# Turning the normalised x with a crossbar DMA instead of TensorE

## The edit

`xhat` is split into fp16 halves in token layout (`x16`, high on ScalarE and low on VectorE, both now from SBUF), one slot earlier than before. SyncE then issues one transposing DMA per sequence, 128 by 1024 fp16, which writes both halves into `xT`. The TensorE transposes of x and the bank `ps_xT` are gone. The x ring has four tiles that are free after `xhat`; the residual x is loaded a second time into `xres`, beside the gate. The pipeline begins at slot -5, the weights' loads come before slot -3, and the store of a sequence is issued in the slot after the one before.

```diff
-        xin = sb("xin", [P, 8, D])
+        xin = sb("xin", [P, 4, D])
+        xres = sb("xres", [P, 4, D])
-        xT_hi = sb("xT_hi", [P, 2, KC, 2 * P], F16)
-        xT_lo = sb("xT_lo", [P, 2, KC, 2 * P], F16)
+        x16 = sb("x16", [P, 2, 2, D], F16)
+        xT = sb("xT", [P, 2, 2 * KC, 2 * P], F16)
-        FIRST, LAST = -4, B + 3
+        FIRST, LAST = -5, B + 3
...
                     if older(b, 4):
-                        sp.wait_ge(o2_rdy, b - 3)
+                        sp.wait_ge(o3_rdy, b - 3)
                     else:
                         sp.wait_ge(emb_ps, 2)
                     sp.dma_start(gate[:, (r - 2) % 4, :], cond[b].partition_broadcast(P)).then_inc(gate_in[(r - 2) % 4], 16)
-                b = seq(i, r, -4)
+                    sp.dma_start(xres[:, (r - 2) % 4, :], x[b]).then_inc(xres_in[(r - 2) % 4], 16)
+                b = seq(i, r, -5)
                 if live(b):
-                    if older(b, 8):
-                        sp.wait_ge(o3_rdy, b - 7)
-                    sp.dma_start(xin[:, (r + 4) % 8, :], x[b]).then_inc(x_in[(r + 4) % 8], 16)
-                b = seq(i, r, 4)
+                    if older(b, 4):
+                        sp.wait_ge(xhat_rdy, b - 3)
+                    sp.dma_start(xin[:, (r + 5) % 4, :], x[b]).then_inc(x_in[(r + 5) % 4], 16)
+                b = seq(i, r, 5)
                 if live(b):
                     sp.wait_ge(o3_rdy, b + 1)
...
-            slots(sp, one, {-2: load_weights, -1: load_biases, 0: load_rest})
+                b = seq(i, r, -3)
+                if live(b):
+                    pp, h = pair_half(r, -3)
+                    sp.wait_ge(xl_rdy, b + 1)
+                    if older(b, 4):
+                        if h:
+                            sp.wait_ge(q_ps, b - 3)
+                        else:
+                            sp.wait_ge(kT_ps, b - 2)
+                    sp.dma_start_transpose(xT[:, pp, :, h * P:(h + 1) * P],
+                                           x16[:, (r - 3) % 2, :, :].rearrange("p l d -> p (l d)")).then_inc(xT_in[(r - 3) % 2], 16)
+
+            before = {-3: load_weights, -1: load_biases, 0: load_rest}
+            for n in range(FIRST, LAST + 2):
+                if n in before:
+                    before[n]()
+                one(n // UNROLL, n % UNROLL)
...
                     if not second:
-                        pe.wait_ge(xTl_rdy, n + 2)
+                        for k in range(2):
+                            pe.wait_ge(xT_in[k], 16 * (nth(i, r, 0, 2) + 1))
...
-                if part(stage, bx, "turn x"):
-                    pe.wait_ge(xhat_rdy, bx + 1)
-                    if older(bx, 1):
-                        pe.wait_ge(xTl_rdy, bx)
-                    for c in range(KC):
-                        mm = pe.transpose(ps_xT[:, c, :], xhat[:, r % 2, c * P:(c + 1) * P], ident[:, :])
-                    mm.then_inc(xT_ps, 1)
...
-                    act.wait_ge(xT_ps, bx + 1)
-                    if older(bx, 4):
-                        act.wait_ge(kT_ps, bx - 2)
-                    nc.scalar.activation(xT_hi[:, pp, :, h * P:(h + 1) * P], ps_xT[:, :, :], ACT.Copy).then_inc(xTh_rdy, 1)
+                    act.wait_ge(xhat_rdy, bx + 1)
+                    if older(bx, 2):
+                        act.wait_ge(xT_in[p1], 16 * nth(i, r, -3, 2))
+                    nc.scalar.activation(x16[:, p1, 0, :], xhat[:, p1, :], ACT.Copy).then_inc(xh_rdy, 1)
...
-                    dve.wait_ge(xTh_rdy, bx + 1)
-                    tt(xT_lo[:, pp, :, h * P:(h + 1) * P], ps_xT[:, :, :], xT_hi[:, pp, :, h * P:(h + 1) * P],
-                       ALU.subtract).then_inc(xTl_rdy, 1)
+                    dve.wait_ge(xh_rdy, bx + 1)
+                    tt(x16[:, p1, 1, :], xhat[:, p1, :], x16[:, p1, 0, :], ALU.subtract).then_inc(xl_rdy, 1)
...
-                    tt(ot[:, p0, :], o2[:, p0, :], xin[:, (r - 4) % 8, :], ALU.add).then_inc(o3_rdy, 1)
+                    pool.wait_ge(xres_in[r % 4], 16 * (nth(i, r, 4, 4) + 1))
+                    tt(ot[:, p0, :], o2[:, p0, :], xres[:, r % 4, :], ALU.add).then_inc(o3_rdy, 1)
```

More of the change, by code:

```diff
@@ L163, in cond_attention @@
         s_lo = sb("s_lo", [P, 2, KC, P], F16)
-        ps_xT = bank("ps_xT")
         ps_k = bank("ps_k")
@@ L183, in cond_attention @@
         o_fac_rdy, oscale_rdy, ohi_rdy, osplit_rdy = (sem(k) for k in ("o_fac_rdy", "oscale_rdy", "ohi_rdy", "osplit_rdy"))
-        x_in = [sem(f"x_in{r}") for r in range(8)]
+        x_in = [sem(f"x_in{r}") for r in range(4)]
+        xres_in = [sem(f"xres_in{r}") for r in range(4)]
         gate_in = [sem(f"gate_in{r}") for r in range(4)]
@@ L189, in cond_attention @@
         xst_rdy, xmv_rdy, xve_rdy, xrs_rdy, xhat_rdy = (sem(k) for k in ("xst_rdy", "xmv_rdy", "xve_rdy", "xrs_rdy", "xhat_rdy"))
-        xT_ps, xTh_rdy, xTl_rdy = (sem(k) for k in ("xT_ps", "xTh_rdy", "xTl_rdy"))
+        xh_rdy, xl_rdy = (sem(k) for k in ("xh_rdy", "xl_rdy"))
+        xT_in = [sem(f"xT_in{r}") for r in range(2)]
         kT_ps, kmx_rdy, km1_rdy, knb_rdy, ek_rdy, rk_rdy, maskr_rdy = (sem(k) for k in ("kT_ps", "kmx_rdy", "km1_rdy", "knb_rdy", "ek_rdy", "rk_rdy", "maskr_rdy"))
@@ L278, in one @@
                     sp.dma_start(gate[:, (r - 2) % 4, :], cond[b].partition_broadcast(P)).then_inc(gate_in[(r - 2) % 4], 16)
-                b = seq(i, r, -4)
+                    sp.dma_start(xres[:, (r - 2) % 4, :], x[b]).then_inc(xres_in[(r - 2) % 4], 16)
+                b = seq(i, r, -5)
                 if live(b):
-                    if older(b, 8):
-                        sp.wait_ge(o3_rdy, b - 7)
-                    sp.dma_start(xin[:, (r + 4) % 8, :], x[b]).then_inc(x_in[(r + 4) % 8], 16)
-                b = seq(i, r, 4)
+                    if older(b, 4):
+                        sp.wait_ge(xhat_rdy, b - 3)
+                    sp.dma_start(xin[:, (r + 5) % 4, :], x[b]).then_inc(x_in[(r + 5) % 4], 16)
+                b = seq(i, r, 5)
                 if live(b):
                     sp.wait_ge(o3_rdy, b + 1)
-                    sp.dma_start(out[b], ot[:, r % 2, :]).then_inc(out_done[r % 2], 16)
-            slots(sp, one, {-2: load_weights, -1: load_biases, 0: load_rest})
+                    sp.dma_start(out[b], ot[:, (r - 5) % 2, :]).then_inc(out_done[(r - 5) % 2], 16)
+                b = seq(i, r, -3)
[14 more added lines that the diff above has]
+                one(n // UNROLL, n % UNROLL)
             for k in range(2):
@@ L360, in k_proj @@
                            [(w_hi["k"][:, c, d * P:(d + 1) * P], w_lo["k"][:, c, d * P:(d + 1) * P],
-                             xT_hi[:, pp, c, :], xT_lo[:, pp, c, :]) for c in range(KC)])
+                             xT[:, pp, c, :], xT[:, pp, KC + c, :]) for c in range(KC)])
                 if half:
@@ L369, in token_proj @@
                 weights(n, key)
-                pe.wait_ge(xTl_rdy, n + 1)
                 if older(n, 1):
@@ L373, in token_proj @@
                 tok = slice(h * P, (h + 1) * P)
-                three(ps[:, :, :], [(xT_hi[:, pp, c, tok], xT_lo[:, pp, c, tok], w_hi[key][:, c, :], w_lo[key][:, c, :])
+                three(ps[:, :, :], [(xT[:, pp, c, tok], xT[:, pp, KC + c, tok], w_hi[key][:, c, :], w_lo[key][:, c, :])
                                     for c in range(KC)]).then_inc(done, 1)
@@ L388, in one @@
             def one(i, r, stage=None):
-                n, b2, b3, b4, bx = (seq(i, r, lag) for lag in (0, 2, 3, 4, -2))
+                n, b2, b3, b4 = (seq(i, r, lag) for lag in (0, 2, 3, 4))
                 p2, p3 = r % 2, (r - 3) % 2
@@ L513, in one @@
             def one(i, r, stage=None):
-                n, b1, b2, b3, bx = (seq(i, r, lag) for lag in (0, 1, 2, 3, -2))
+                n, b1, b2, b3, bx = (seq(i, r, lag) for lag in (0, 1, 2, 3, -3))
                 p0, p1, p3 = r % 2, (r - 1) % 2, (r - 3) % 2
@@ L575, in one @@
                 if part(stage, bx, "x"):
-                    pp, h = pair_half(r, -2)
-                    act.wait_ge(xT_ps, bx + 1)
-                    if older(bx, 4):
-                        act.wait_ge(kT_ps, bx - 2)
-                    nc.scalar.activation(xT_hi[:, pp, :, h * P:(h + 1) * P], ps_xT[:, :, :], ACT.Copy).then_inc(xTh_rdy, 1)
+                    act.wait_ge(xhat_rdy, bx + 1)
+                    if older(bx, 2):
+                        act.wait_ge(xT_in[p1], 16 * nth(i, r, -3, 2))
+                    nc.scalar.activation(x16[:, p1, 0, :], xhat[:, p1, :], ACT.Copy).then_inc(xh_rdy, 1)
                 if part(stage, b2, "yhat"):
@@ L706, in one @@
             def one(i, r, stage=None):
-                n, b1, b2, b3, b4, bx = (seq(i, r, lag) for lag in (0, 1, 2, 3, 4, -2))
+                n, b1, b2, b3, b4, bx = (seq(i, r, lag) for lag in (0, 1, 2, 3, 4, -3))
                 p0, p1, p3 = r % 2, (r - 1) % 2, (r - 3) % 2
@@ L721, in one @@
                 if part(stage, bx, "x"):
-                    dve.wait_ge(x_in[(r + 2) % 8], 16 * (nth(i, r, -2, 8) + 1))
```

(13 more changed lines are left out.)

## What the kernel has to compute

```python
xn = layer_norm(x, norm_g, norm_b)
q = (xn @ Wq + bq).reshape(B, T, H, dh)
k = (xn @ Wk + bk).reshape(B, T, H, dh)
v = (xn @ Wv + bv).reshape(B, T, H, dh)
q = softmax(q, axis=-1)
k = softmax(k, axis=1)
ctx = einsum('bnhd,bnhl->bhdl', k, v)
y = einsum('bnhd,bhdl->bnhl', q, ctx).reshape(B, T, D)
scale, shift = split(silu(emb) @ emb_W + emb_b, 2, axis=-1)
h = layer_norm(y, sn_g, sn_b) * (1.0 + scale) + shift
return x + gate_msa * (silu(h) @ out_W + out_b)
```

## The kernel as it stood

| What | Value |
|---|---|
| median of 3 runs (lowest to highest) | 1826.69 us (1824.65 to 1827.85) |
| span of the profiled execution | 1825.9 us |
| PE busy | 1765.5 us (97%) |
| DVE busy | 1394.7 us (76%) |
| POOL busy | 1332.4 us (73%) |
| ACT busy | 1118.4 us (61%) |
| HBM read and written | 74.46 MB and 33.55 MB |
| load of one x tile, from issue to landing | 2.9 us |

### Its profile

The page is one execution under the profiler, slowest core; times in us unless marked ns, Lnnn a source line. Parts: engine busy times, 40 slices in busy tenths (PEclk is TensorE's granted clock), DMA queues, the critical chain, the costliest instruction groups (busy, mean ns, idle before and its releaser), DMA issues.

```text
span 1825.9 us, 39719 instructions
## 1 busy us (share of the span) xinstructions
PE 1765.5 (97%) x12917; PEld 1171.7 (64%) x12917; DVE 1394.7 (76%) x3129; ACT 1118.4 (61%) x2725; POOL 1332.4 (73%) x1302
## 2 busy tenths in 40 slices
PE   7699999999999999999999999999999999999996
PEld 5466666666666666666666666666666666666663
DVE  5577877877777777877877777877777778778775
ACT  4366666666566565666666565665666666666664
POOL 0467777777777777777777777777777777777776
PEclk9899999999999999999999999999999999999999
DMA  5011121121121121211111121211211211211211
GB/s 196 30 36 53 54 71 53 58 66 53 55 70 54 56 67 54 65 59 53 64 60 53 56 69 54 65 58 54 70 54 53 68 56 53 66 58 53 70 41 52
DMA packets 58835, 110.96 MB, mean 61 GB/s; under 512 B 6364, under 2 KB 6392, under 8 KB 58616
## 3 DMA queue, kind: packets, MB, share of 16 engines
q1 hardware_dynamic: 58560, 108.03, 18.8%
q10 hardware_dynamic: 56, 0.01, 0.0%
HBM read 74.46 MB, written 33.55 MB: 59 GB/s over the span
## 4 chain that ended last, share of the span: by engine, by line
PE 72%; issue 9%; DVE 8%; POOL 6%; ACT 5%; DVEq 0%; DMA 0%; ACTq 0%; POOLq 0%
PE ps_q L301 14%; PE ps_o L301 14%; PE ps_v L301 14%; PE ps_k L301 13%; PE ps_qy L301 4%; PE ps_kc L301 4%; PE ps_qy L406 3%; PE ps_xT L436 3%; PE ps_kc L397 2%; PE ps_yT L415 2%; POOL qn L879 2%; ACT w_v L532 2%; DVE qsum L763 1%; DVE q L713 1%; DVE qT_lo L727 1%
## 5 line engine op out<-in xcount | busy, mean ns | idle before, releaser
L532 ACT ACTIVATE w_v<-ps_yT,tab 128x128 f32<-128x128 f32 x512 | 192.8, 457 | 243.3 <-DVE tab L736 243.3
L874 POOL TENSOR_TENSOR c_lo<-w_k,c_hi 128x512 f16<-128x512 f32 x128 | 148.1, 1157 | 210.6 <-ACT c_hi L546 210.6
L301 PE MATMUL ps_k<-xT_hi,w_hi_k 128*128 128x256 f16 x1024 | 279.2, 273 | 0.1
L301 PE MATMUL ps_k<-xT_hi,w_lo_k 128*128 128x256 f16 x1024 | 279.1, 273 | 0.0
L301 PE MATMUL ps_k<-xT_lo,w_hi_k 128*128 128x256 f16 x1024 | 279.1, 273 | 0.0
L585 ACT ACTIVATE yhat<-ps_qy,ynm,yrs 128x512 f32<-128x512 f32 x128 | 99.6, 778 | 266.8 <-DVE ynm L800 266.8
L894 POOL TENSOR_TENSOR w_o<-w_o,embw 128x512 f32<-128x512 f32 x128 | 162.9, 1273 | 120.0 <-DVE w_o L805 120.0
L561 ACT ACTIVATE ek<-ps_k,knb,qk_fac 128x128 f32<-128x128 f32 x512 | 225.2, 446 | 7.6 <-DVE knb L754 7.6
L879 POOL TENSOR_TENSOR qn<-qe,rq 128x512 f32<-128x512 f32 x128 | 173.6, 1356 | 49.4 <-DVE rq L765 49.4
L301 PE MATMUL ps_o<-w_hi_o,s_hi 128*128 128x512 f16 x512 | 194.1, 379 | 3.3 <-POOL s_lo L882 3.3
L301 PE MATMUL ps_q<-w_hi_q,xT_hi 128*128 128x512 f16 x512 | 195.6, 382 | 0.0
(11 more groups left out here) (150 smaller groups left out, 4878.1 us busy)
## 6 DMA issues: line engine op xcount, KB each, us to landing
xin<-in_x_dram SPq DMA_DIRECT2D x128, 256.0 KB, 2.9
embw<-in_cond_dram SPq DMA_DIRECT2D x128, 256.0 KB, 4.1
out_dram<-w_q SPq DMA_DIRECT2D x128, 256.0 KB, 3.1
embw<-in_L_cond_emb_W_dram SPq DMA_DIRECT2D x1, 2048.0 KB, 15.1
w_k<-in_L_cond_Wk_dram SPq DMA_DIRECT2D x4, 256.0 KB, 4.9
w_v<-in_L_cond_Wv_dram SPq DMA_DIRECT2D x1, 1024.0 KB, 7.8
w_q<-in_L_cond_Wq_dram SPq DMA_DIRECT2D x1, 1024.0 KB, 10.0
w_o<-in_L_cond_out_W_dram SPq DMA_DIRECT2D x1, 1024.0 KB, 17.2
```

The lines of the kernel that those rows point to most:

```text
L301: mm = pe.matmul(out_ap, lhsT, rhs, start=(at == 0), stop=(at == total - 1))
L532: u = nc.scalar.activation(u32[:, p3, c, :], ps_yT[:, c, :], ACT.Identity, bias=tab[:, (r - 3) % 4, T_B + c:T_B + c + 1], scale=tab[:, (r ...
L874: tt(c_lo[:, p0, :, :], ctx32[:, p0, :, :], c_hi[:, p0, :, :], ALU.subtract).then_inc(cl_rdy, 1)
```

## A guess before measuring

The prediction took TensorE to bound the kernel where the change acts: 1826.7 us, minus 53 for the transposes, plus 5 for the start, gives 1779 us, with a range of 1766 to 1806 us.

## Timing with the edit

The kernel now needs 5.1% more time.

The changed kernel takes 1918.71 us (median of 4, 1916.77 to 1921.09) against 1825.67 us (median of 4) of the kernel before: a ratio of 1.051, with a 95% interval of 1.0495 to 1.0525. It is 93 us slower.

What follows compares the result with a forecast made beforehand.

Steps and rivals of the forecast that it cites:

- TensorE loses 0.43 us a sequence, the time of the four transposes: Transposes of x on TensorE: removing them saves 0.43 us a sequence, about 55 us over 128, about 53 us outside the start.
- That time comes off the end, since TensorE bounds the kernel and the input of y is ready in time: At y's matmul: it could start at 902.32, its last GpSimd input c_lo ready at 901.66, so about 53 us come off.
- VectorE and ScalarE keep one operation each of the same size, and both have room: Operations on ScalarE and VectorE: one of the same size stays on each, with room; VectorE was busy 467.74 of 600 us.
- DMA has room for two more transfers of 256 KB: Second load of x and transposing copy: DMA sum 4.4 us in 13.2, with about a slot for turned x to land.
- The start costs 5 us: At the start: SyncE waits for the split x before issuing biases and last weights, adding an estimated 5 us.
- The way to a slower kernel: a crossbar DMA too slow for the slot: Transposing DMA some 16 times slower than a plain copy: 17.5 us a sequence, kernel about 2240 us; slower overall had 0.18.

## Afterwards

### Why the prediction was wrong

The prediction gave 1779 us and faster; the kernel took 1918.71 us, 93 us more than before. Point by point:

- **TensorE loses 0.43 us a sequence, the time of the four transposes.** Right at the spot: the y matmuls followed the output projection after 0.21 instead of 0.65 us. (For the 125 sequences that were counted it is 54 us, where the sum had 53.)
- **That time comes off the end, since TensorE bounds the kernel and the input of y is ready in time.** This step failed. A busy share of 595.20 in 600 us showed that TensorE was full, not that it alone set the slot, the loop's step of one sequence. With three of the four transposes left out of the loop of the kernel before, and nothing else changed, 17 us came back of the 36 us: the one long slot of each pass went from 14.14 to 13.12 us, and the others stayed at 13.1 to 13.3 us. A closed ring of VectorE, ScalarE and GpSimd operations, each waiting for the one ahead (VectorE's `ynm`, `q` and `tab`, ScalarE's `c_hi` and exp, VectorE's `rq`, GpSimd's `qn`, `s_lo`, `v_lo` and `yrs`, then `ynm` again), was as long as that. The prediction looked at one wait behind the removed work (`c_lo`, with 0.66 us to spare) and not at the ring.
- **VectorE and ScalarE keep one operation each of the same size, and both have room.** This step failed as well, and it is the main cause of the loss. The subtraction for the low half kept its 0.69 us, but one of its two inputs moved from PSUM to SBUF, so that both are there, and GpSimd's `v_lo` beside it went from 1.15 to 1.60 us in the median. `v_lo` stands in the ring, and slots went from some 13.2 to 13.6 us and more. With that one input read from PSUM again (the low half left zero) the kernel took 1844.66 us: 74 of the 93 us were gone, `v_lo` took 1.16 us, and slots were 13.1 to 13.4 us (a part of the 74 us came from VectorE's stall at the loop's return, which fell with it from about 5.7 to about 4.5 us). VectorE's idle time did not matter, because GpSimd paid.
- **DMA has room for two more transfers of 256 KB.** In sum it has: the transposing DMA landed in 3.1 us and TensorE did not wait for xT in the steady loop. What was left out is when they run. SyncE issues the three copies of gate and x right behind the transposing DMA, at the end of the slot, since their own waits are over by then. Every eighth slot the loop goes back to its start there, and VectorE's next instructions come by DMA too: the first packet of the instruction queue came 1.9 to 2.7 us after VectorE's last operation, where the kernel before had one within 0.4 us. VectorE's stall went from 2.47 to 6.05 us, with a fall of the granted clock behind it (0.76 in the mean over the next slot). With the four transfers issued after VectorE's restart at the turns the kernel took 1883.87 us, and with only the three copies held 1883.33 us: 35 us less than 1918.71 us, and in this kernel the copies make them.
- **The start costs 5 us.** About right: VectorE's first `q` came 4.6 us later.
- **The way to a slower kernel: a crossbar DMA too slow for the slot.** Not what happened: the kernel is slower by another way, and the transposing DMA landed in 3.1 us.

With both causes taken away (the low half from PSUM, and the four transfers held back at the turns) the kernel took 1826.68 us, 0.9995 of the time before (0.9985 to 1.0004). So they account for the 93 us. The saving of TensorE does not show in that sum because a longer turn takes it back: the seven ordinary slots of a pass take 92.67 us there against 93.64 us before, and the slot of the turn takes 16.76 against 15.77 us. By estimate, 13 turns of 1.0 us and the start, some 5 us later, come to about the 17 us that the run with fewer transposes gained.

Two things stay open. The stall with the transfers held is 3.4 us and not the 2.4 us of before: two 8 KB packets of the instruction queue come after VectorE's end there, where the kernel before has one there and another 1.6 to 2.0 us ahead of VectorE's end; the reason was not tried. And with `yrs` moved ahead of `v_lo` on GpSimd the stall fell to 3.4 us although the copies stayed, and the data queue had 82.5% of the DMA engines in the 1.7 us behind VectorE's end at one turn: the first instruction packet came 0.1 to 0.4 us after VectorE's end. So copies at the turn are not enough to hold the instructions up; what else it takes was not tried by itself.

### What to carry to other kernels

Before you price time taken off the fullest engine, follow each other engine's queue once round a slot: if the operations wait for one another in a ring, the ring's length is a second bound, and idle time on its engines is not room. When an operation's input moves between PSUM and SBUF, look at what GpSimd does at that moment, not only at the operation's own duration. And copies whose waits are already over run when the instruction ahead of them in the issuing engine's order runs: see what they meet there, the return of a loop above all.

### What the runs showed of the hardware

VectorE and GpSimd slowed each other when both worked on SBUF: `v_lo` 1.16 to 1.60 us beside a VectorE subtraction with both inputs in SBUF, and back to 1.16 us with one of them in PSUM when it started at the same point; with `yrs` moved ahead of `v_lo`, `yrs` went from 0.55 to 0.99 us and VectorE's 128x1 `ynm` from 0.16 to 1.11 us. The Trainium skill (SBUF — State Buffer, "Who interferes with whom") says that a VectorE instruction with two SBUF inputs contends with a GpSimd instruction that reads SBUF, and that one with at most one SBUF input does not, outside the two-port modes; the traces agree, in both directions.

VectorE's stall at the return of the loop was 2.3 to 2.5 us in the kernel before, with no data DMA beside it, 5.2 to 6.3 us in the changed one, behind the copies, and 3.4 to 3.9 us in it with the copies held back; with `yrs` ahead of `v_lo` it was 3.2 to 3.5 us beside the copies. In the changed kernel, and with transfers held, VectorE restarted 1.8 to 1.9 us after the last packet of the instruction queue had landed. The granted clock over the slot behind a stall had a mean of 1.00 after 2.47 us, 0.88 after 3.44 us and 0.76 after 6.05 us. The Trainium skill (Runtime: NRT & Kernel Launch, "Instruction fetch mechanics") says that a taken branch whose target is outside the fetched window forces a DMA fetch before execution goes on; the 8 KB packets of an instruction queue in each of these gaps agree with it.

A crossbar DMA of 128 by 1024 fp16 kept SyncE's queue for 1.23 us and landed in 3.1 us, beside 4.1 to 4.4 us for the 256 KB copies that it was bunched with.
